# The last gated chunk of a fused transformer kernel in two halves of 128 tokens, its float32 products on whole operands

## The diff under test

Gated chunk 7 (`LAST`) goes in two halves of 128 tokens, each with functions of its own (`last_sync`, `last_tensor`, ...), in the turns of `LAST_TURNS` (the digit is the half). The first half works in banks 6, 0, 1 and 4, the second in 2, 0 and 1. The local output of chunk 7 goes in two halves as well, the second in the bank of the weighted values. The products up and down of this chunk are float32 products of the whole operands, so that the copies of `normed` and of the hidden values in parts and their rests are not made; VectorE adds the epsilon that GpSimd added. Each half has its own store. The orders of the last chunks change on all engines, also for some pieces of gated chunks 4, 5 and 6 among those of the attention.

```diff
--- before.py
+++ after.py
@@ -113,6 +113,29 @@
         at_least(dve, self.z_ready, self.tiles * (n - 1))
         for t in range(self.tiles):
             nc.vector.bn_aggr(self.mean_var[:, t, :], self.stats[:, t, :]).then_inc(self.mv_done, 1)
+
+    def find_stats_of(self, nc, dve, y, n, t):
+        at_least(dve, self.mv_done, self.tiles * (n - 1))
+        nc.vector.bn_stats(self.stats[:, t, :], y).then_inc(self.bn_done, 1)
+        dve.wait_ge(self.bn_done, self.tiles * (n - 1) + t + 1)
+        at_least(dve, self.rstd_done, n - 1)
+        at_least(dve, self.z_ready, self.tiles * (n - 1))
+        nc.vector.bn_aggr(self.mean_var[:, t, :], self.stats[:, t, :]).then_inc(self.mv_done, 1)
+        dve.wait_ge(self.mv_done, self.tiles * (n - 1) + t + 1)
+        nc.vector.tensor_tensor(self.var_eps[:, t:t + 1], self.mean_var[:, t, 1:2], self.consts["eps"][:, 0:1],
+                                ALU.add).then_inc(self.eps_added, 1)
+
+    def find_rstd_of(self, nc, pool, n, t):
+        pool.wait_ge(self.eps_added, n + t)
+        at_least(pool, self.z_ready, self.tiles * (n - 1))
+        nc.gpsimd.tensor_tensor(self.rstd[:, t:t + 1], self.var_eps[:, t:t + 1], self.consts["minus_half"][:, 0:1],
+                                ALU.pow).then_inc(self.rstd_done, 1)
+
+    def apply_to(self, nc, dve, y, n, t):
+        dve.wait_ge(self.rstd_done, n + t)
+        dve.wait_ge(self.mv_done, self.tiles * (n - 1) + t + 1)
+        nc.vector.tensor_scalar(self.z[:, t, :], y, self.mean_var[:, t, 0:1], self.rstd[:, t:t + 1],
+                                ALU.subtract, ALU.mult).then_inc(self.z_ready, 1)
...
                     yield "heads", m, pair // 2
                 if pair == PAIRS - 1:
                     yield "out", m, 0
+                    if m == LAST:
+                        yield "out", m, 1
+
+    def place_of_out(self, m, half):
+
+        if m < LAST:
+            return self.misc_bank, slice(0, SEQ)
+        return (self.misc_bank, self.pv_bank)[half], slice(P * half, P * half + P)
 
...
             else:
                 if m == 0:
                     pe.wait_ge(self.wo_in, 16 * 2)
+                bank, tokens = self.place_of_out(m, i)
                 pe.wait_ge(self.o_ready, 2 * (m + 1))
-                self.misc_bank.take(pe, (self.out_written, m + 1))
+                bank.take(pe, (self.out_written, m + i + 1))
                 for p in range(PAIRS):
-                    mm = nc.tensor.matmul(self.misc[:, 0:SEQ], self.wo[layer][:, p, :], self.o_sb[:, p, :],
+                    mm = nc.tensor.matmul(bank.all[:, tokens], self.wo[layer][:, p, :], self.o_sb[:, p, tokens],
                                           start=(p == 0), stop=(p == PAIRS - 1))
                 mm.then_inc(self.out_done, 1)
...
                 normalise_pair(m, i)
             elif kind == "out":
-                dve.wait_ge(self.out_done, m + 1)
-                nc.vector.tensor_tensor(self.x1T.of(m), self.misc[:, 0:SEQ], self.src[layer].of(m),
+                bank, tokens = self.place_of_out(m, i)
+                dve.wait_ge(self.out_done, m + i + 1)
+                nc.vector.tensor_tensor(self.x1T.of(m)[:, tokens], bank.all[:, tokens], self.src[layer].of(m)[:, tokens],
                                         ALU.add).then_inc(self.out_written, 1)
...
-               7: (6, 6, 6, 0, 6, 0, 6)}
+               LAST: ((6, 6, 0, 1, 4, 6, 6), (2, 2, 2, 0, 1, 2, 2))}
...
-SHIFTED_BY_PE = (6, 7)
+SHIFTED_BY_PE = (6,)
...
+LAST_TURNS = {"sync": "01", "tensor": "01010001110101", "vector": "0101000110101011", "scalar": "01000111", "gpsimd": "010101"}
...
+    def last_sync(self, sp, half):
+        sp.wait_ge(self.ln_out.z_ready, self.TILES * (BATCH - 1) + half + 1)
+        sp.dma_start(self.out[SEQ * (BATCH - 1) + P * half:SEQ * (BATCH - 1) + P * half + P, :],
+                     self.ln_out.z[:, half, :]).then_inc(self.stored, 16)
+        if half == 1:
+            sp.wait_ge(self.stored, 16 * (BATCH + 1))
+        yield
+
+    def last_tensor(self, pe, half):
+
+        nc, before, c = self.nc, self.before, LAST
+        at_t, at_z, at_up, at_out, at_y = self.places(c, half)
+        ident, tokens = self.consts["ident"][:, :], slice(P * half, P * half + P)
+        pe.wait_ge(before.out_written, c + half + 1)
+        at_t.take(pe, (self.ln.z_ready, self.TILES * c + half + 1))
+        if half == 0:
+            pe.wait_ge(self.cleared, 2)
+        nc.tensor.transpose(at_t.all[:, 0:D], self.x1T.of(c, 1)[:, tokens], ident)
+        nc.tensor.matmul(at_t.all[:, 0:HALF], self.x1T.of(c)[:, tokens], ident[:, 0:HALF],
+                         start=True, stop=True).then_inc(self.t_done, 1)
+        yield
+
+        at_z.take(pe, (self.normed_ready, c + half + 1))
+        nc.tensor.transpose(at_z.all[:, 0:P], self.ln.z[:, half, :], ident).then_inc(self.zt_done, 1)
+        yield
+
+        pe.wait_ge(self.normed_ready, c + half + 1)
+        for m in range(GB):
+            at_up[m].take(pe, (self.hid_whole, GB * (c + half) + m + 1))
+            for e in (1, 0):
+                mm = nc.tensor.matmul(at_up[m].all[:, P * e:P * e + P], self.w1[1][:, e, m, :], self.normed[:, tokens],
+                                      start=True, stop=True)
+            mm.then_inc(self.up_done, 1)
+            yield
+
+        for k in range(GB):
+            pe.wait_ge(self.hid_whole, GB * (c + half) + k + 1)
+            if k == 0:
+                at_out.take(pe, (self.out_taken, c + half + 1))
+            mm = nc.tensor.matmul(at_out.all[:, 0:P], self.w2[1][:, k, :], self.whole[k][:, tokens],
+                                  start=(k == 0), stop=(k == GB - 1))
+        mm.then_inc(self.out_done, 1)
+        yield
+
+        at_y.take(pe, (self.ln_out.z_ready, self.TILES * (BATCH - 1) + half + 1))
+        nc.tensor.transpose(at_y.all[:, 0:D], self.sum_sb[:, tokens], ident).then_inc(self.turned_out, 1)
+        yield
+
+    def last_scalar(self, act, half):
+        nc, c = self.nc, LAST
+        at_t, at_z, at_up, at_out, at_y = self.places(c, half)
+        tokens, gain_offset = slice(P * half, P * half + P), self.gain_offset[1]
+        act.wait_ge(self.zt_done, c + half + 1)
+        if half == 0:
+            act.wait_ge(self.normed_split, c)
+        nc.scalar.activation(self.normed[:, tokens], at_z.all[:, 0:P], ACT.Identity, bias=gain_offset[:, 1:2],
+                             scale=gain_offset[:, 0:1]).then_inc(self.normed_ready, 1)
+        yield
+
+        for m in range(GB):
+            n = GB * (c + half) + m
+            act.wait_ge(self.up_done, n + 1)
+            at_least(act, self.hid_whole, n - 1)
+            nc.scalar.activation(self.gate[n % 2][:, 0:P], at_up[m].all[:, P:2 * P], ACT.Gelu,
+                                 bias=self.b1[1][:, 1, m:m + 1]).then_inc(self.gate_done, 1)
+            yield
+
+    def last_vector(self, dve, half):
+        nc, c = self.nc, LAST
+        at_t, at_z, at_up, at_out, at_y = self.places(c, half)
+        tokens, place = slice(P * half, P * half + P), BATCH - 1
+        dve.wait_ge(self.t_done, c + half + 1)
+        self.ln.find_stats_of(nc, dve, at_t.all[:, 0:D], c + 1, half)
+        yield
+        if half == 0:
+            dve.wait_ge(self.zt_done, c)
+        self.ln.apply_to(nc, dve, at_t.all[:, 0:D], c + 1, half)
+        yield
+
+        for m in range(GB):
+            n = GB * (c + half) + m
+            dve.wait_ge(self.gate_done, n + 1)
+            if half == 0:
+                dve.wait_ge(self.hid_ready, GB * (c - 1) + m + 1)
+            nc.vector.scalar_tensor_tensor(self.whole[m][:, tokens], at_up[m].all[:, 0:P], self.b1[1][:, 0, m:m + 1],
+                                           self.gate[n % 2][:, 0:P], ALU.add, ALU.mult).then_inc(self.hid_whole, 1)
+            yield
+
+        dve.wait_ge(self.out_done, c + half + 1)
+        dve.wait_ge(self.both_added, place + half + 1)
+        nc.vector.scalar_tensor_tensor(self.sum_sb[:, tokens], at_out.all[:, 0:P], self.b2[1][:, :], self.sum_sb[:, tokens],
+                                       ALU.add, ALU.add).then_inc(self.out_taken, 1)
+        yield
+        dve.wait_ge(self.turned_out, place + half + 1)
+        self.ln_out.find_stats_of(nc, dve, at_y.all[:, 0:D], place + 1, half)
+        yield
+        if half == 0:
+            dve.wait_ge(self.stored, 16 * place)
+        self.ln_out.apply_to(nc, dve, at_y.all[:, 0:D], place + 1, half)
+        yield
+
+    def last_gpsimd(self, pool, half):
+        nc, c, place = self.nc, LAST, BATCH - 1
+        tokens = slice(P * half, P * half + P)
+        self.ln.find_rstd_of(nc, pool, c + 1, half)
+        yield
+        pool.wait_ge(self.before.out_written, c + half + 1)
+        if half == 0:
+            pool.wait_ge(self.turned_out, place)
+        nc.gpsimd.tensor_tensor(self.sum_sb[:, tokens], self.x1T.of(c)[:, tokens], self.xT.of(c)[:, tokens],
+                                ALU.add).then_inc(self.both_added, 1)
+        yield
```

(61 more changed lines are left out.)

## The computation

```python
def _layer(x, wqkv, qs, ksc, wo, lg, lb, w1, b1, w2, b2):
    ...                                   # local attention over windows of 64 -> o
    x = x + o @ wo                        # the "local output"
    h = shift_token(x)                    # upper 64 features come from the token before
    mu = h.mean(-1, keepdims=True)
    var = h.var(-1, keepdims=True)
    h = (h - mu) / jnp.sqrt(var + 1e-05) * lg + lb
    h = h @ w1 + b1                       # 128 -> 2 * 341
    a, g = jnp.split(h, 2, axis=-1)
    h = a * jax.nn.gelu(g, approximate=False)
    x = x + h @ w2 + b2
    return x
for l in range(DEPTH):                    # DEPTH = 2, x is (2, 1024, 128)
    x = _layer(x, ...)
...
x = _layernorm(x + _L1_ffn_ref(x, ...), axis=-1)
```

## The kernel as it stood

| what | value |
|---|---|
| time, median of 3 runs (lowest, highest) | 432.0 us (431.4, 432.81) |
| time of the profiled execution | 431.52 us |
| its slowest core (core 7), from first to last instruction | 429.5 us |
| spans of its 8 cores | 424.8 to 429.5 us |
| granted TensorE clock, mean of the cores | 0.968 to 0.984 |
| busy on core 7: TensorE, VectorE, ScalarE, GpSimd | 391.2, 335.6, 298.4, 186.7 us |
| chain that ended last: PE, DVE, POOL, issue, ACT, DMA | 50, 15, 11, 9, 9, 3 % |

### One profiled run, no edit

One profiled execution on the slowest core, in us unless ns is written; L12 is line 12 of the kernel. 1 busy time (PEld: TensorE's weight loads), 2 busy tenths in 40 slices (PEclk: granted clock), 3 DMA queues, 4 the chain that ended last, 5 costly groups with the idle time before them and its releaser, 6 DMA issues.

```text
span 429.5 us, 10451 instructions; the slowest of 8 cores (424.8 to 429.5 us)
## 1 busy us (share of the span) xinstructions
PE 391.2 (91%) x3772; PEld 277.6 (65%) x3772; DVE 335.6 (78%) x759; ACT 298.4 (69%) x605; POOL 186.7 (43%) x288
## 2 busy tenths in 40 slices
PE   6599988999998999999999899988999999989877
PEld 5445343458875677565546677776877787777676
DVE  3677999984147586989998899999898898966645
ACT  1316785885335484865778788999899998979642
POOL 6176761100010032132586857755848583831202
PEclk9658999999999999999999899999999999999989
DMA  6444322400001112223001151010010101010000
GB/s 155 102 143 136 85 76 47 137 4 2 1 0 41 37 24 55 51 74 89 5 3 27 32 181 40 2 29 12 14 27 14 28 2 39 2 40 14 2 14 24
DMA packets 26929, 19.42 MB, mean 45 GB/s; under 512 B 4192, under 2 KB 23648, under 8 KB 26880
## 3 DMA queue, kind: packets, MB, share of 16 engines
q1 hardware_dynamic: 24288, 17.59, 15.5%
q10 hardware_dynamic: 2592, 1.18, 1.1%
HBM read 8.60 MB, written 0.52 MB: 21 GB/s over the span
## 4 chain that ended last, share of the span: by engine, by line
PE 50%; DVE 15%; POOL 11%; issue 9%; ACT 9%; DMA 3%; SPq 1%; DVEq 0%; POOLq 0%; ACTq 0%
PE psum L85 19%; DVE attention_row_max L608 5%; POOL local_qk L1505 5%; PE psum L570 4%; POOL local_rlength L1517 4%; PE psum L523 4%; PE psum L553 3%; ACT local_prob_q L1457 3%; PE psum L1809 3%; PE psum L858 2%; PE psum L1265 2%; PE psum L333 2%; PE psum L1240 1%; PE psum L1285 1%; DVE local_terms L1330 1%
## 5 line engine op out<-in xcount | busy, mean ns | idle before, releaser
L608 DVE TENSOR_REDUCE attention_row_max<-psum 128x2 f32<-128x512 f32 x128 | 81.9, 684 | 17.0 <-PE psum L523 15.9
L652 ACT ACTIVATE attention_prob<-psum 128x512 f32<-128x512 f32 x128 | 71.8, 599 | 23.8 <-PE psum L553 22.2
L1505 POOL TENSOR_TENSOR local_qk<-local_terms 128x256 f32<-128x256 f32 x64 | 46.4, 745 | 28.3 <-DVE local_terms L1330 28.2
L1517 POOL TENSOR_TENSOR local_rlength<-local_length_held,base_minus_half 128x8 f32<-128x8 f32 x32 | 53.4, 1669 | 2.7
L1457 ACT ACTIVATE local_prob_q<-psum,local_bias,local_rlength 128x128 f32<-128x128 f32 x128 | 48.6, 468 | 4.3 <-DVE local_bias L1365 4.1
L85 PE MATMUL psum<-local_w_qkv_parts,local_shifted_parts 128*128 128x512 f32 x144 | 45.4, 426 | 3.8 <-DVE local_terms L1330 1.4
L85 PE MATMUL psum<-network_hid,network_h_parts 128*128 128x512 f32 x192 | 47.2, 399 | 0.0
L523 PE MATMUL psum<-attention_k_stack,attention_q_stack 64*128 64x256 bf16 x256 | 40.4, 285 | 3.8 <-DVE attention_row_max L608 2.2
L553 PE MATMUL psum<-attention_q_stack,attention_k_stack 64*128 64x256 bf16 x256 | 40.4, 276 | 2.8 <-ACT attention_prob L652 1.8
L1330 DVE TENSOR_TENSOR local_terms<-psum,local_rotary 128x512 f32<-128x512 f32 x64 | 41.0, 682 | 1.1 <-ACT local_squares L1416 0.9
L85 PEld LDWEIGHTS psum<-network_hid,network_h_parts 128*128 128x128 f32 x192 | 35.1, 188 | 9.6 <-issue 1.7
(11 more groups left out here) (203 smaller groups left out, 955.7 us busy)
## 6 DMA issues: line engine op xcount, KB each, us to landing
attention_q_stack<-attention_qk_part SPq DMA_DIRECT2D x48, 64.0 KB, 2.0
attention_k_stack<-attention_qk_part SPq DMA_DIRECT2D x30, 64.0 KB, 2.0
local_v_middle<-local_v SPq DMA_DIRECT2D x12, 132.0 KB, 2.3
local_w_qkv<-in_local_w_qkv SPq DMA_DIRECT2D x2, 768.0 KB, 6.9
attention_k_stack<-attention_qk_part ACTq DMA_DIRECT2D x18, 64.0 KB, 2.3
network_whole<-in_ffn_h SPq DMA_DIRECT2D x1, 1024.0 KB, 7.2
network_hid<-in_ffn_h SPq DMA_DIRECT2D x1, 1024.0 KB, 6.8
gated_w<-in_gated_w SPq DMA_DIRECT2D x2, 384.0 KB, 4.4
```

What stands on the lines that cost most here:

```text
L608: self.nc.vector.tensor_reduce(self.row_max[m % 2][:, :, 2 * u + e], self.scores_q[e], AX.X, ALU.max).then_inc(self.max_found, 1)
L652: self.nc.scalar.activation(self.prob[u % 4][:, e, :, :], self.scores_k[e], ACT.Exp, scale=float(HD) ** -0.5).then_inc(self.exp_done, 1)
L1505: nc.gpsimd.tensor_tensor(to[:, :, e, :], own[:, :, e, :], other[:, :, 1 - e, :], ALU.add).then_inc(self.added, 1)
L1517: nc.gpsimd.tensor_tensor(self.rlength[m % T_RING][:, use, :], self.length2_held[:, use, :], self.consts["minus_half"][:, 0:LHEADS], ALU.p ...
```

## Timing with the edit

New time over old: 0.9928, so faster.

The kernel after takes 429.4 us (median), against 432.4 us for the kernel before in the same executions; the ratio is 0.9928, with a 95% interval of 0.9908 to 0.9948, so 3.1 us less (2.2 to 4.0). The ratio leaves out 3 of the 14 executions of the kernel after, in which one die ran disturbed (454.5 to 464.8 us); without them its median is 429.0 us. The profiled execution took 429.45 us; its slowest core, core 0, spans 427.6 us, the other seven 421.3 to 424.4 us.

What follows compares the result with a forecast made beforehand. One chain of dependent steps through gated chunk 7, engines waiting for each other, was taken to bound the kernel's end; 0.9 + 0.4 + 1.0 + 0.6 - 0.6 + 0.9 = 3.2 us off gave 428.8 us, between 426.6 and 431.2.

Steps and rivals of the forecast that it cites:

- The parts: Chunk 7's products up and down: dropping copies in parts and their rests takes 0.9 and 0.4 us off the chain.
- the second write and rest of the normalised input: Before the first product up: high-part write (0.46 us) and rest (0.43 us) are both waited for; removal saves 0.9 us.
- the last rest of the hidden values: Before the last products down: removing the last of three rests, with its wait, saves some 0.4 us.
- The clock: At the products up, which began at half clock: earlier work behind a shorter pause gives 0.9 us back, uncertain.
- The halves: Chunk 7 in two halves: 1.0 us off for narrower end operations and store, 0.6 off for overlap, 0.6 back.
- the narrower operations and the smaller store at the end: End piece: half-wide sum, transposes, statistics and scalings save 0.9 us, the store 0.1 us.
- the overlap of the halves: Start of chunk 7: first half is gated while the second is still being normalised, saving 0.6 us.
- the term for turns: Chunk 7: six half gates and turns between the halves on VectorE give back about 0.6 us.
- three things that together might bring 434 us: VectorE finishes chunk 6's hidden values before first-half scaling, moved pieces delay attention, half clock hits float32 products; slower: chance 0.07.

## Looking back

### Why the time fell by 3 us as forecast, and which step of the sum was wrong

**The main cause.** The gain lies in the last 20 us, from the first product of the last local output to the end of the last scaling and the store, and two things carry it. First, TensorE no longer stands idle for 2.15 us ahead of the transposes of the last z, so that its clock doesn't fall: before, six cores of eight ran at half clock behind this pause and took 19.1 us from the last local output to the last scaling, against 17.66 us on the two others. With eight fillers (small products that nobody reads) moved into that pause of the kernel before and nothing else changed, all eight cores took 17.7 us; the mean over the cores is 1.1 us less. Over several executions the mean span of the cores fell by 1.0 us (standard error 0.4), while the time, by 0.4 us less (1.9 less to 1.1 more), can't be told from that of the kernel before. Second, the products of whole operands need no second write, no rests and two products fewer behind each hidden block: with this added to the fillers, over 256 tokens as before, the stretch was 16.24 us, another 1.43 us less, the mean span 2.5 us (0.3) and the time 1.9 us (0.4 to 3.3) below the kernel before. Going to halves on top, as the change does, gave 16.38 us, and a store that ends 0.26 us sooner behind the last scaling (2.01 against 2.27 us). So of 2.6 us, 1.1 is the clock, 1.4 the parts and 0.1 the halves. On a core that had lost the clock before it is 3.0 us. The measured 3.1 us (2.2 to 4.0) leaves no room that has to be filled by the changed order of the earlier pieces. That order was not run by itself; in three kernels that have it, the mean span fell by as much as the stretch and the store give, within 0.4 us, so that an effect of some tenths could still hide there.

**The parts: right in their sum, not one by one.** I had counted 0.9 us for the second write and rest of the normalised input and 0.4 us for the last rest of the hidden values, 1.3 us. The run with whole operands alone measured 1.43 us. Its products up began only 0.66 us sooner, since the products down of chunk 6 stood ahead of them on TensorE, and the wider float32 products up took 0.20 us back. At the other end, from the last hidden block to the addition behind the products down, 0.97 us went: not only the rest but the sum of products as well, as one whole product is left there where nine in parts had taken 1.35 us. The Trainium skill, page "FP8 and Floating Point Precision", section "TensorE Precision Notes", has true float32 go four times through the array. This trace agrees: four float32 products of 256 columns of the local output took 1.80 us in the chain before, 0.45 us each, and six products of the split form of the same width 0.71 us, 0.12 us each, so that one whole product costs a little more than the three that it replaces (0.45 against 0.36 us).

**The clock: right in kind, too small for the cores it concerns.** I had counted 0.9 us and called it uncertain. It is 1.46 us (19.12 - 17.66) on six of eight cores and nothing on the others. A half clock of three microseconds in the profile of the slowest core was not a fixed cost of the kernel: core 0 had the same pause and kept the full clock. With the fillers taken out of the kernel after, TensorE waited 1.13 us and, behind nine products, another 0.32 us; one core of eight fell to 0.50 and took 17.76 us. The Trainium skill, page "TensorE: Matmul & The Clock Gate", section "HAM oscillation — how this bites in real kernels", names idle gaps between matmuls as what brings the half rate; the traces here agree in kind: 2.15 us of idleness stood ahead of it in the kernel before, and no core showed it once the gap was filled to 0.36 us. But the same 2.15 us left two cores of eight at the full clock.

**The halves: wrong.** I had taken 1.0 us off for the narrower operations and the smaller store at the end, 0.6 us for the overlap of the halves, and 0.6 us back for their turns: 1.0 us in all. It was 0.1 us. The step that failed is the term for turns. Overlap and turns were to cancel; against whole operands without halves they cost 0.7 us, as the last addition into the sum began 13.3 us behind the start of the stretch instead of 12.6. The second half's products down had ended at 421.73, and this addition stood in VectorE's order behind the statistics of the first half, until 422.50. With the addition moved ahead of those statistics, the second half's statistics ahead of the first half's scaling, and fillers out of the way of its transpose, the addition began at 12.6 us and the stretch fell from 16.38 to 15.43 us: 0.73 us for the first of these moves, 0.22 us for the other two together. So the narrower operations and the smaller store gave the 1.0 us that I had taken (0.9 us in the change, 1.1 us in this order: 0.8 us behind the addition, 0.3 us behind the last scaling), and overlap and turns cancel only in the better order.

At the start the halves lost time too: the first scaling came at 6.4 us instead of 5.3, since chunk 6's hidden work was put ahead of it. I had named that place as one of three things that together might bring 434 us, and had put no price on it in the sum. But moving the scaling to 4.0 us alone gained 0.1 us, as the products up wait for the second half's transpose anyway.

A narrower operation also saves less than half. On ScalarE a gate of 256 columns took 0.48 us before and one of 128 columns 0.38 us in the chain after, so that the six half gates take 0.8 us more of ScalarE's time than three whole ones (6 x 0.38 - 3 x 0.48). The Trainium skill, page "ScalarE: Activation LUTs", section "What ACT_TABLE_LOAD costs", gives 280 ns and 0.833 ns for each column; an estimate from it is 0.39 and 0.49 us, and the trace agrees.

**Why the total was still right: by luck.** 0.9 us too much for the halves was made up by the clock being worth 0.6 us more on the cores that had lost it, and by 0.1 us more for the parts. That 428.8 us was forecast and 429.4 us measured is thus no proof of the terms.

**What stays open.** Whether well-threaded halves gain more than 0.8 us over whole operands without halves (16.24 to 15.43 us, read on eight cores of one execution; 1.1 us with the store) was not settled: with the first half put further ahead the stretch was 16.0 us, since its lead ran into chunk 6's last LayerNorm. Halves with products in parts were not run.

### What to carry to other kernels

A chain of short steps between engines at the end of a kernel is read piece by piece on every core, since a pause that costs some cores the clock and others not makes the profile of the slowest one look like a fixed cost; harmless products in the pause are the cheapest repair, and belong to the baseline before anything else is given credit. When such a chain is split in two, price the places in each in-order engine where a ready step of the second half stands behind a step of the first: one such place took 0.73 us of the 1.1 us that the split could give here. Dropping conversions and rests that lie between dependent steps gained more, although the product that replaces them is slower.

### What was not expected of the hardware

The half clock behind one and the same pause came on six cores of eight and not on the other two, in one program and one execution: after 2.15 us of idleness core 7 ran at 0.50 from 415 to 418 us, and core 0, after the same pause, at 1.00. A split pause whose longest piece was 1.13 us still brought it on one core of eight.

The time of an execution follows its slowest core, and the cores reach the last stretch 4 to 6 us apart (402.9 to 409.2 us after), so that 1.1 us gained on the mean core is hard to see in the time, which fell by 0.4 us with an interval from 1.9 less to 1.1 more.
